# Self-attention scores in a three-row-block fp32r product, and flat per-batch instruction orders on all engines

**Profiler page.** One profiled execution on the slowest core, in us unless ns is written; L12 is line 12 of the kernel. 1 busy time (PEld: TensorE's weight loads), 2 busy tenths in 40 slices (PEclk: granted clock), 3 DMA queues, 4 the chain that ended last, 5 costly groups with the idle time before them and its releaser, 6 DMA issues. The chain is left out here.

```text
span 1033.8 us, 18374 instructions
## 1 busy us (share of the span) xinstructions
PE 914.8 (88%) x6296; PEld 683.6 (66%) x6296; DVE 645.4 (62%) x1538; ACT 398.7 (39%) x722; POOL 220.5 (21%) x261
## 2 busy tenths in 40 slices
PE   5899999889999998825999995899999999999995
PEld 4766666556666664424777774366788888787872
DVE  4433445655666542475555554788888887887876
ACT  3134445334555534322554542233223433423432
POOL 4041000000000001104222211555532523222200
PEclk9768999889999978967999998899999999999996
DMA  8201111101111111041222222911100001010000
GB/s 231 77 14 43 55 33 43 33 12 35 52 43 43 44 62 65 5 153 50 69 68 68 67 57 90 340 53 41 42 31 11 23 19 31 8 45 1 11 11 21
DMA packets 50384, 56.94 MB, mean 55 GB/s; under 512 B 15590, under 2 KB 41494, under 8 KB 50166
## 3 DMA queue, kind: packets, MB, share of 16 engines
q1 hardware_dynamic: 46885, 46.46, 14.3%
q0 software_dynamic: 3408, 9.31, 3.2%
HBM read 39.58 MB, written 11.40 MB: 49 GB/s over the span
## 5 line engine op out<-in xcount | busy, mean ns | idle before, releaser
L413 DVE TENSOR_REDUCE at_negmax<-ps 128x4 f32<-128x1024 f32 (+1 forms) x96 | 104.1, 1084 | 130.1 <-PE ps L748 129.4
L551 ACT ACTIVATE a_pt<-ps 128x1024 f32<-128x1024 f32 (+1 forms) x96 | 97.7, 1020 | 84.8 <-PE ps L732 84.7
L748 PE MATMUL ps<-at_k,at_q 32*128 32x256 f32 x512 | 78.0, 424 | 5.3 <-DVE at_negmax L413 5.3
L732 PE MATMUL ps<-at_q,at_k 32*128 32x256 f32 x512 | 76.0, 426 | 0.0
L620 POOL TENSOR_TENSOR rstd<-var,minus_half 128x2 f32<-128x2 f32 x16 | 11.2, 699 | 298.4 <-DVE var L372 298.4
L1214 ACT ACTIVATE e_g<-ps,e_b 128x128 f32<-128x128 f32 x156 | 44.6, 368 | 70.6 <-PE ps L1159 70.6
L1168 PE MATMUL ps<-moe_w,e_gTh 128*128 x312 | 61.0, 294 | 11.7 <-DVE e_gTl L1251 11.6
L1669 POOL TENSOR_TENSOR c_qrn<-c_qss,minus_half 128x8 f32<-128x8 f32 x32 | 53.0, 1667 | 74.3 <-DVE c_qss L1770 74.2
L1168 PEld LDWEIGHTS ps<-moe_w,e_gTh 128*128 128x128 f32 x312 | 47.9, 188 | 28.5 <-issue 28.5
L1131 POOL DMA_INDIRECT e_xs<-mo_rows,e_ids x39 | 39.0, 1000 | 119.1 <-PE ps L1140 101.0
L732 PEld LDWEIGHTS ps<-at_q,at_k 32*128 32x128 f32 x512 | 46.0, 197 | 20.1 <-issue 16.8
(11 more groups left out here) (322 smaller groups left out, 2065.7 us busy)
## 6 DMA issues: line engine op xcount, KB each, us to landing
moe_raw<-in_moe_w SPq DMA_DIRECT2D x16, 512.0 KB, 3.9
y_slots<-e_ys SPq DMA_DIRECT2D x39, 128.0 KB, 1.7
at_q<-at_qk SPq DMA_DIRECT2D x32, 64.0 KB
mo_rows<-a_tmp SPq DMA_DIRECT2D x8, 256.0 KB, 2.1
c_w<-in_l_w SPq DMA_DIRECT2D x2, 1024.0 KB, 13.4
c_mT<-m_rows SPq DMA_DIRECT2D x16, 128.0 KB, 3.0
out<-x SPq DMA_DIRECT2D x16, 128.0 KB, 1.7
x<-in_x SPq DMA_DIRECT2D x1, 1536.0 KB, 10.1
```

The source lines that it names most:

```text
L413: dve.tensor_reduce(dst, src, X, ALU.max, negate=True).then_inc(s["maxe"], 1)
L551: act.activation(pt[0:k.NK, r % PT, :, :], ps[0:k.NK, b:b + 2, :], ACT.Exp, scale=float(k.hd) ** -0.5)\
L732: ins = pe.matmul(bank(g, 512, k.NK)[:, n * S:(n + 1) * S], keys(i, c, g)[:, kc * P:kc * P + k.NK], q[i % 3][band(g), c, :], start=True, s ...
L748: ins = pe.matmul(bank(MX + j)[:, o * w:(o + 1) * w], q[f % 3][band(g), c, tt * P:(tt + 1) * P], keys(f, c, g), start=True, stop=True)
```

**Starting point.**

| what | value |
|---|---|
| time, median of 3 | 1041.57 us (1037.87 to 1049.09) |
| time of the profiled execution | 1035.51 us |
| its span | 1033.8 us |
| TensorE (PE) busy | 914.8 us, 88% |
| VectorE (DVE) busy | 645.4 us, 62% |
| ScalarE (ACT) busy | 398.7 us, 39% |
| GpSimd (POOL) busy | 220.5 us, 21% |

**Task.**

```
x = x + tanh(g_xattn[0]) * _L0_xattn_ref(_layernorm(x), ctx, ctx, ...)
x = x + tanh(g_ffn[0]) * _L0_ffn_ref(_layernorm(x), ...)
...
# inside _L0_ffn_ref: B, S, D, H = 8, 256, 256, 16; KPH = 8
scores = einsum('bhsk,bhtk->bhst', Q[..., :KPH], K) / sqrt(KPH)
attn = softmax(scores, axis=-1)
ao = einsum('bhst,bhtv->bhsv', attn, V)
...
```

**Change tried.** Scores of the self-attention: q and k are split into a high part that fp32r holds and the rest, the low part. ScalarE writes the high parts (`qe`), VectorE the low ones (the new `ql`), into a buffer of four rows of blocks (q low, k high, q high, k low; the middle two are the old `qk`). Copies then put three blocks of 8 rows into each band: q low, q high, q high against k high, k low, k high. One fp32r product over these rows takes the place of the fp32 product over 8 rows; the row for the maximum moves from 8 to 24. The copies of a self-attention batch go from 9 to 16. The copy of a row of zeros stays for the cross-attention, from another source, and falls away for the self-attention.

```
-    counts.update(max=R, maxe=R, sc=R, exp=R, free=U, ave=U, qd=16 * (5 if cross else 9), nd=16 * 4)
+    counts["qh"] = 0 if cross else 1
+    counts.update(max=R, maxe=R, sc=R, exp=R, free=U, ave=U, qd=16 * (5 if cross else 16), nd=16 * 4)
...
+                return k[i % 3][band(g), c, :].bitcast(F32R)
...
+                return q[i % 3][band(g), c, :].bitcast(F32R)
...
+                return a if kind_of(i).cross else a[0:3 * SELF.hd, :]
...
+                def ql(f):
+                    after(dve, "qh", upto("qh", f + 1))
+                    after(dve, "qd", upto("qd", f))
+                    for u in range(2):
+                        ins = dve.scalar_tensor_tensor(halves[:, 3 * u, :], qk_ps[:, u, :], bqk["b_"][:, u:u + 1], qk[:, 1 - u, :],
+                                                       ALU.add, ALU.subtract)
+                    ins.then_inc(s["qe"], 1)
...
-                            sp.dma_start(q[f % 3][head, :, :], qk[g * n:(g + 1) * n, 0, :]).then_inc(s["qd"], 16)
-                            sp.dma_start(k[f % 3][head, :, :], qk[g * n:(g + 1) * n, 1, :]).then_inc(s["qd"], 16)
-                    sp.dma_start(q[f % 3][hd::BAND, :, :], zeros[0:G, :].unsqueeze(1).to_broadcast([G, NC, S]))\
-                        .then_inc(s["qd"], 16)
+                            own = slice(g * n, (g + 1) * n)
+                            for part in range(2):
+                                rows = slice(g * BAND + part * hd, g * BAND + (part + 1) * hd)
+                                pair = halves[own, 2 * part:2 * part + 2, :].rearrange("p u s -> p (u s)").bitcast(F32)
+                                sp.dma_start(both_qk[f % 3][rows, :, :, :].rearrange("r c u s -> r c (u s)"), pair)\
+                                    .then_inc(s["qd"], 16)
+                            high = slice(g * BAND + 2 * hd, g * BAND + 3 * hd)
+                            sp.dma_start(q[f % 3][high, :, :], halves[own, 2, :].bitcast(F32)).then_inc(s["qd"], 16)
+                            sp.dma_start(k[f % 3][high, :, :], halves[own, 1, :].bitcast(F32)).then_inc(s["qd"], 16)
+                    if kf.cross:
+                        sp.dma_start(q[f % 3][hd::BAND, :, :], q[f % 3][BAND - 1::BAND, :, :]).then_inc(s["qd"], 16)
```

Orders: the word lists and `pipeline` are gone; each engine has its calls written out for all 16 batches, in an order that differs from batch to batch. One self-attention batch of TensorE, before as words and after as calls:

```
-    "sc0 max2 xT sc1 max3 qk sc2 max4 at sc3 pv0 max5 aoT sc4 max6 o pv1 sc5 max7 moT sc6 mT first0 lg pv2 sc7 first1 v pv3",
...
+                    do_mT(11); do_sc(10, 5); do_sc(10, 6); do_lg(9); do_sc(10, 7); do_v(12); do_max(12, 0); do_xT(13)
+                    do_pv(10, 2); do_max(12, 1); do_qk(13); do_max(12, 2); do_pv(10, 3); do_sc(11, 0); do_sc(11, 1)
+                    do_max(12, 3); do_at(10); do_max(12, 4); do_sc(11, 2); do_sc(11, 3); do_aoT(10); do_max(12, 5); do_pv(11, 0)
+                    do_o(10); do_sc(11, 4); do_max(12, 6); do_sc(11, 5); do_sc(11, 6); do_max(12, 7); do_moT(10); do_pv(11, 1)
```

More of the change, by code:

```diff
@@ L30 @@
 BAND = 32
[L32 to L35, removed]
 EARLY_E = 6
 PIECE_AT = {i: n for n, i in enumerate([1, 2, 3, 4, 5, 6, 8, 9, 10, 11, 12, 13])}
-def orders(pe, dve, act, pool="rstd", sp="qd rows nd w"):
-    return {"PE": pe.split(), "DVE": dve.split(), "ACT": act.split(), "POOL": pool.split(), "SP": sp.split()}
-CROSS_ORDER = orders(
[3 rows of a table removed]
[L48 to L60, removed]
[3 rows of a table removed]
-SELF_ORDER = orders(
[3 rows of a table removed]
-LAST_SELF_ORDER = orders(
[4 rows of a table removed]
[L73 to L82, removed]
 FIRST_CTX = 2
@@ L228, in attention @@
             bqk = {k.tag: tb(k.tag + "bqk", [P, 2]) for k in (CROSS, SELF)}
-            bv = {k.tag: tb(k.tag + "bv", [P, 256]) for k in (CROSS, SELF)}
+            bv_both = tb("bv", [P, 256])
+            bv = {k.tag: bv_both for k in (CROSS, SELF)}
             bo = {k.tag: tb(k.tag + "bo", [P, D]) for k in (CROSS, SELF)}
@@ L233, in attention @@
             rb = tb("rb", [P, E])
-            zeros = tb("zeros", [P, D])
-            qk = tb("qk", [P, 2, S])
+            halves = tb("qk", [P, 4, S], F32R)
+            qk = halves[:, 1:3, :].bitcast(F32)
             def head_buffers(n):
-                return tb(f"q{n}", [P, NC, S]), tb(f"k{n}", [P, NC, S]), tb(f"v{n}", [P, TPB, H, BAND])
+                w = tb(f"qk{n}", [P, NC, 2, S])
+                return w[:, :, 0, :], w[:, :, 1, :], tb(f"v{n}", [P, TPB, H, BAND]), w
             own = head_buffers(0)
@@ L248, in attention @@
                 zbuf.update(wv=over("z_wv", [P, KD, INNER]), vv=over("z_vv", [P, INNER]))
-            q, k, v = (list(bufs) for bufs in zip(own, second, head_buffers(2)))
+            q, k, v, both_qk = (list(bufs) for bufs in zip(own, second, head_buffers(2)))
             negmax = tb("negmax", [P, TPB, H])
@@ L269, in late_words @@
             def late_words(eng, name):
-                return {word: lambda _, n, step=step: step(n) for word, step in zwords[name](eng).items()}
+                return zwords[name](eng)
             PV, ONE, MX, PT = 4, 5, 6, 4
@@ L298, in keys, with queries, without_max, max_row @@
                     return kk[band(g), c, SC * i:SC * (i + 1)]
-                return k[i % 3][band(g), c, :]
+                return k[i % 3][band(g), c, :].bitcast(F32R)
+            def queries(i, c, g):
+                if kind_of(i).cross:
+                    return q[i % 3][band(g), c, :]
+                return q[i % 3][band(g), c, :].bitcast(F32R)
+            def without_max(i, a):
+                return a if kind_of(i).cross else a[0:3 * SELF.hd, :]
+            def max_row(i):
+                return CROSS.hd if kind_of(i).cross else 3 * SELF.hd
             def values(i, kc, h):
@@ L307, in tiles @@
                 return TPB * (i % B)
[L309 to L316, removed]
             def after(eng, name, n):
@@ L506, in gat, with gai @@
                     dve.drain()
[L508 removed]
+                def gai(n):
                     ts = GATED[n]
@@ L536, in qe @@
                         act.wait_ge(s["cq"], 16 * G)
+                    cross = kind_of(f).cross
                     for u in range(2):
-                        ins = act.activation(qk[:, u, :], qk_ps[:, u, :], ACT.Identity, bias=bqk[kind_of(f).tag][:, u:u + 1])
-                    ins.then_inc(s["qe"], 1)
+                        high = qk[:, u, :] if cross else halves[:, 2 - u, :]
+                        ins = act.activation(high, qk_ps[:, u, :], ACT.Identity, bias=bqk[kind_of(f).tag][:, u:u + 1])
+                    ins.then_inc(s["qe" if cross else "qh"], 1)
                 def mTe(f):
@@ L543, in mTe @@
                     after(act, "nd", upto("nd", f))
-                    act.activation(nm[:, :], mT_ps, ACT.Copy).then_inc(s["mTe"], 1)
+                    act.activation(nm[:, :] if kind_of(f).cross else nm[:, :].bitcast(F32R), mT_ps, ACT.Copy).then_inc(s["mTe"], 1)
                 def ex(i, r):
@@ L732, in sc @@
                             ins = pe.matmul(bank(g, 512, k.NK)[:, n * S:(n + 1) * S],
-                                            keys(i, c, g)[:, kc * P:kc * P + k.NK], q[i % 3][band(g), c, :],
+                                            keys(i, c, g)[:, kc * P:kc * P + k.NK], queries(i, c, g),
                                             start=True, stop=True)
@@ L747, in max_ @@
                         for j, g in enumerate(groups(m + 1)):
-                            ins = pe.matmul(bank(MX + j)[:, o * w:(o + 1) * w], q[f % 3][band(g), c, tt * P:(tt + 1) * P],
-                                            keys(f, c, g), start=True, stop=True)
+                            ins = pe.matmul(bank(MX + j)[:, o * w:(o + 1) * w], without_max(f, queries(f, c, g))[:, tt * P:(tt + 1) * P],
+                                            without_max(f, keys(f, c, g)), start=True, stop=True)
                     ins.then_inc(s["max"], 1)
@@ L864, in va @@
                     ins.then_inc(s["vap"], 1)
-                return {**late_words(pe, "PE"), "ct": ct, "kp": kp, "va": va, "xT": xT_, "qk": qk_, "v": v_, "sc": sc, "max": max_, "first": max_, "mT": mT_, "pv": pv, "at": at,
+                return {**late_words(pe, "PE"), "ct": ct, "kp": kp, "va": va, "xT": xT_, "qk": qk_, "v": v_, "sc": sc, "max": max_, "mT": mT_, "pv": pv, "at": at,
                         "aoT": aoT_, "o": o_, "moT": moT_, "lg": lg}
@@ L876, in _ @@
                 def _(sp):
+                    step = sp_steps(sp)
+                    do_nd, do_qd, do_rows, do_w, do_zc, do_zd, do_zl = (step[n] for n in "nd qd rows w zc zd zl".split())
                     cflat = t["ctx"].rearrange("b s d -> (b s) d")
@@ L922, in _ @@
                                          allow_slow_non_contiguous=True).then_inc(s["cb"], 16)
-                    pipeline("SP", sp_steps(sp), first=-1, last=0)
+                    do_nd(0); do_qd(1); do_qd(2); do_nd(1)
                     sp.wait_ge(s["zero"], 1)
@@ L926, in _ @@
                         for h in range(TPB):
```

(94 more changed lines are left out.)

99 lines of the change are left out of this document (75 added, 24 removed), and 12 rows, old and new, of tables (CROSS_ORDER, FIRST_SELF_ORDER, LAST_SELF_ORDER, SELF_ORDER).

**After the run.** The edit saved 5.7% of the run time.

The changed kernel takes 982.70 us (978.39 to 984.49, 4 runs) against 1039.72 us (1036.08 to 1049.09) before: ratio 0.9433 (of the mean times), 95% interval 0.9388 to 0.9479. That is 57 us less, where 36 had been forecast, and 2 us under the low end of the range. Executions more than 1.5% slower than the fastest of their kernel, which ran at a lower mean granted clock, are left out of the ratios.

The account below looks back on a forecast made before the run. TensorE was taken to set the steady self-attention's pace, then a copy loop near 20 us a batch. 32 us from 7.5 batches plus 4 us from the cross part's orders gave 1006 us from 1041.57, range 985 to 1029.

Parts of the forecast that it names:

- a score group fall from 1.2 us to some 0.65 us: Self-attention scores on TensorE: four fp32r products per band replace eight fp32 matmuls, 1.2 us falling to some 0.65 us.
- the forecast number: Steady self-attention batches: each was to take 4.3 us less, 20 us in place of 24.3 us.
- the orders as a term of 4 us in the cross part: Cross part: the new orders may give 4 us, where TensorE idles 2 to 3 us in 25 us.
- TensorE's idle 2 to 3 us in 25: Cross part: TensorE's idle time, 2 to 3 us in 25 us, from which the new orders may give 4 us.
- a steady batch of 20 us: Steady self-attention: a batch taken as 20 us, 4.3 us less; TensorE alone would need some 19 us.
- The 24.3 us of before: Steady self-attention before the change: one batch takes 23.60 + 0.70 = 24.3 us by the beat of the rstd operation.
- a chain of copies: Self-attention batch: three maximum rounds of 2.2 us, low halves 1 us, copies 10.7 us, landing about 2 us: near 20 us.
- The strongest way to the other side: Self-attention copies: 1 us issue each makes the loop 26 us, kernel near 1055 us; chance 0.05 slower by over 1%.
- 32 us of product: Self-attention: the cheaper score product saves 4.3 us a batch, for 7.5 batches' worth 32 us.

**Why the prediction was right or wrong.**

**What made the kernel 57 us faster.** The measured cause is the pair of new orders and cheaper product, and the orders are the part without which the other gives nothing. The new orders with the old fp32 scores ran at a ratio of 0.9723 to the kernel before (28 us). The new scores in the old orders ran at 1.0102, a small loss, and at 0.9991 with half of their copies on a second queue. Both together are at 0.9433, so on the new orders the product is worth 0.9433 / 0.9723 = 0.970, another 3.0%. The table cuts one profiled execution of each kernel at VectorE's reciprocal, which normalises each batch once; the turn holds the last cross batch and the first self-attention batch, the tail the last two batches, the routing and the first work of the next layer. "Product alone" is the new scores in the old orders; its execution took 1063.11 us, where the median is 1054.47.

| stage, us in the profiled executions | before | orders alone | product alone | both |
|---|---|---|---|---|
| six cross batches | 118.6 | 100.9 | 129.8 | 101.4 |
| turn to self-attention | 63.2 | 62.2 | 64.5 | 54.5 |
| five steady self-attention batches | 126.0 | 136.9 | 135.6 | 115.3 |
| tail | 72.0 | 55.7 | 72.9 | 48.5 |

**Right: the direction, and what the product takes from TensorE.** The prediction had a score group fall from 1.2 us to some 0.65 us; it takes 0.50 us at the full clock. In the new orders the cheaper product cuts the steady stage from 136.9 to 115.3 us, 4.3 us a batch, which is the forecast number; the forecast had it against the old orders.

**Wrong, and the step that put the time outside the range: the orders as a term of 4 us in the cross part, and no term for them in the tail.** The prediction took TensorE's idle 2 to 3 us in 25 as all there was to win in the cross part. Its six batches gave 17.2 us, and the orders alone give all of it. Idle time fell by 6.7 us (11.2 to 4.5), but busy time fell as well, by 10.4 us for the same products: two score groups on different bands now run side by side (16 records in 1.12 us, where 8 took 1.09), and the granted clock rose from 0.92 to 0.96. All kernels in the new orders agree (100.9 to 102.1 us), and 118.6 us is the shortest of the four in the old orders (118.6 to 129.8). Busy TensorE time had been read as needed time; it held products that ran alone in two of four bands, and products at the lower clock. By busy time times clock, an estimate, some 5.7 us of the 10.4 are the side-by-side products and some 4.7 us the clock. The prediction counted the tail's two batches like any others, 8.6 us by the product; the tail gave 23.5 us. Before, TensorE was idle 72.04 - 61.76 = 10.3 us in it at a clock of 0.83; after, 4.7 us at 1.00. With the orders alone it took 55.7 us at 1.00, so by this cut about 16 us are the orders' and 7 us the product's.

**Wrong in size the other way: a steady batch of 20 us, 4.3 us less than before.** The batch takes 115.25 / 5 = 23.05 us. The 24.3 us of before were too few as well: they are the first beat of the rstd operation, and the next three are 25.1 us each, as this row shows (24.40 us idle and 0.70 busy):

```profile
286.42 0.70 POOL L620 TENSOR_TENSOR rstd<-var,minus_half 128x2 f32<-128x2 f32 x1 [24.40 <-DVE var L372]
```

So a batch fell by 2.1 us (125.98 - 115.25 over five). The prediction made its 20 us from a chain of copies: three rounds of the maximum, low halves, 10.7 us of issue, 2 us landing. Copies do issue at 0.67 us as assumed, but that loop is not the limit: TensorE's waits for these copies sum to 2.7 us in 140 us of the trace after, with half of the copies on a second queue the changed kernel's steady batch fell by only 1.3 us, and in the old orders a batch at a clock of 0.75 took 27.03 us with one queue and 27.04 us with two.

What had been left out is the clock. The steady stage before ran at 0.99, with TensorE busy 124.26 of 125.98 us; after, it is busy 102.76 of 115.25 us, and the clock is 0.84. In one stretch of that trace, 285 to 295 us, TensorE is busy without a break at 0.50, which at the full clock would be 5 us of work in 10 us. In the old orders this took back more than the product gave: with fewer matmul records (906 for 1226) the stage went from 126.0 to 135.6 us at a clock of 0.80, and to 131.6 us at 0.76 with two queues. That the clock and not the order sets such a batch is shown by four batches of the execution with two queues, with the same 186 matmul records each: 27.04, 27.04 and 27.07 us at 0.73 to 0.75, but 24.20 us at 0.93. The gain of 21.6 us that the product still makes in the new orders stands against a steady stage that the new orders made 10.9 us longer with the old product.

**The strongest way to the other side did not come.** A copy that takes 1 us to issue would have made the loop 26 us; copies stayed near 0.7 us (0.67 alone, 1.44 for two wide ones), and moving half of them to another queue brought the changed kernel only 7.8 us by medians.

**The sum.** 32 us of product, over 7.5 self-attention batches, and 4 us of orders in the cross part had been forecast. Cut at the reciprocal of the last cross batch, the cross part went from 148.1 us (216.29 - 68.19) to 124.0 (192.89 - 68.86), 24.1 us less where 4 had been forecast; with the orders alone it took 125.7 us. The self-attention up to the routing went from 231.7 us to 195.7, 36.0 us less where 32 had been forecast; the start and what follows the attention took 2.9 us back. So the range failed on the orders' gain in the cross part: with 4 us there the kernel would have ended near 1003 us, by estimate (982.70 + 20.1), inside it. That the self-attention came near its 32 us is luck: its steady batches gave half of their share, and the tail, with the orders' gain in it, made it up.

What stays open: which gap makes the clock fall at which moment, and so whether the copies' waits are the ones that matter. Issuing the maximum's products twice, so as to keep TensorE busier, took 984.27 us once and 1003.83 to 1011.18 us three times; the profile, of the execution with 1003.83 us, has the steady batches at a clock of 0.82, so it did not settle this.

**What to carry to other kernels.**

A TensorE that is busy all the time need not be doing needed work at full speed: before sizing a reordering, look at which row bands neighbouring groups use, and multiply busy time by the granted clock. Work taken out of a full TensorE opens gaps, and with them a lower clock can take the gain back (here 124.26 us busy of 125.98 at a clock of 0.99 became 110.39 of 135.61 at 0.80): the same cheaper product was worth 3.0% in an order laid out for it, and in the old one it lost 1.0%, or gave nothing with a second queue for its copies. When all orders are laid out anew, size every stage that they touch, the last steps of the pipeline too.

**What the runs showed of the hardware.**

Fewer matmuls took longer: with the cheaper product in the old orders, 906 matmul records took 135.61 us at a mean granted clock of 0.80 (131.56 us at 0.76 in a second kernel), against 1226 in 125.98 us at 0.99 before. Within one execution, the same 186 records took 24.20 us at 0.93 and 27.04 us at 0.75. In the changed kernel a wait of 1.56 us, in 5 us in which TensorE was busy for 3.10 us, stood ahead of 10 us at 0.50.

An fp32 product shows as two matmul records and takes 1.13 us for a group of four on two bands; an fp32r product of three stacked 8-row blocks shows as one record and takes 0.50 us for such a group, both at the full clock. Two fp32 groups of eight records on different bands ran side by side: 16 records in 1.12 us, where 8 on two bands took 1.09 us.
